# Decoder layer on one core: two of the first batch's head pairs stacked through memory instead of by placement matmuls, and the order of the work around them

## What was changed

Pairs 2 and 3 of batch 0 (slots 1 and 3) are no longer placed by matmuls. Their rows, the odd partitions of the pieces, are stored to memory as soon as they are there (`odd_out`) and loaded into slots 1 and 3 (`odd_load`); their norm rows are copied from norm_pair (`odd_norms`). GpSimd sets those slots to one first. These transfers stand on the queue ahead of the stores of pieces 2 and 3. The transposes of batch 1 use m_ps[0] and m_ps[1], free after the second placement, instead of o_ps, and stand directly behind each other; the first values of batch 0 are moved ahead of the distances of pair 2, and both first projections of batch 1 ahead of the distances of pair 3.

```diff
--- before.py
+++ after.py
@@ -177,6 +177,7 @@
 
         ones_set = sem("ones_set")
         norm_first = sem("norm_first")
+        odd_ld = sem("odd_ld")
         norm1_first = sem("norm1_first")
         norm_pair_set = sem("norm_pair_set")
         const_pool = sem("const_pool")
@@ -320,13 +321,11 @@
             def load(pb, u, first=False):
 
                 c = u // 2
-                if first and u == 2:
-                    sp.wait_ge(ones_set, 2)
                 if not first:
                     sp.wait_ge(a_mm, H * (pb - 1) + HC * (c + 1))
                     sp.wait_ge(z_mm, HC * (pb - 1) + QUAD * (c + 1))
                     sp.wait_ge(b_mm, H * (pb - 1) + HC * (c + 1))
-                sp.wait_ge(piece_st[u], 32 * (pb + c))
+                sp.wait_ge(piece_st[u], 32 * (pb + 1))
                 stack = (k_stack, q_stack)[u % 2]
                 src = piece_dram[cell_of(pb, u)].rearrange("a i (d z h) s -> z (a i d) h s", z=2, h=QUAD)
                 for z in range(2):
@@ -368,7 +367,38 @@
                 load(pb, 3, False)
                 norm_rows(pb, 1)
 
+            def odd_out(u):
+
+                cell = piece_dram[cell_of(0, u)].rearrange("a i p s -> p (a i) s")[1:P:2]
+                sp.wait_ge(piece1, u + 1)
+                sp.dma_start(cell[:, TOP_AT[u], :], piece[1:P:2, u, 0:1, :].bitcast(F32).to_broadcast([HALF, 2, S])).then_inc(piece_st[u], 16)
+                sp.wait_ge(rest_dve, u + 1)
+                sp.dma_start(cell[:, REST_AT[u], :], piece[1:P:2, u, 1:2, :].bitcast(F32)).then_inc(piece_st[u], 16)
+
+            def odd_load(u):
+
+                sp.wait_ge(ones_set, 4)
+                sp.wait_ge(piece_st[u], 32)
+                src = piece_dram[cell_of(0, u)].rearrange("a i (d z h) s -> z (a i d) h s", z=2, h=QUAD)
+                for z in range(2):
+                    sp.dma_start((k_stack, q_stack)[u][HALF * z:HALF * z + NORM, 1:QUAD:2, :].bitcast(F32), src[z][:, 1:QUAD:2, :]).then_inc(odd_ld, 16)
+
+            def odd_norms():
+
+                sp.wait_ge(ones_set, 4)
+                sp.wait_ge(norm_pair_set, 1)
+                for w, stack in enumerate((k_stack, q_stack)):
+                    for i in range(2):
+                        src, at = HALF * i + 32 * w, NORM + 2 * (1 - w) + i
+                        sp.dma_start(stack[at:at + HALF + 1:HALF, 1:QUAD:2, :].bitcast(F32),
+                                     norm_pair[src + 1:src + HC:2, :].bitcast(F32)).then_inc(odd_ld, 16)
+
             rows_in(1)
+            odd_out(0)
+            odd_out(1)
+            odd_norms()
+            odd_load(0)
+            odd_load(1)
             for u in range(2, 4):
                 top_out(0, u)
                 rest_out(0, u)
@@ -401,8 +431,8 @@
                 if close:
                     pe.wait_ge(added, past(4 * (pb - 2) + c + 1))
                 elif pb == 1:
-                    pe.wait_ge(*((norm_rest, 1) if c == 0 else (x_parts, C + 1)))
-                bank = o_ps if pb == 1 else m_ps[c]
+                    pe.wait_ge((placed_act, placed_dve)[c], 2)
+                bank = m_ps[c]
                 for t in range(T):
                     last = tr(bank[:, t * P:(t + 1) * P], x2b[:, T * pb + t, c * P:(c + 1) * P], ident[:])
                 last.then_inc(xT_mm, 1)
@@ -413,9 +443,7 @@
                 high, low = (next_high, next_low) if pb == 1 else (xT_high, xT_low)
                 if u == 0:
                     pe.wait_ge(x_parts, 2 * pb + 2)
-                if pb == 1 and c == 0:
-                    pe.wait_ge((placed_act, placed_dve)[u], QUAD)
-                elif c == 1 and not alone:
+                if c == 1 and not alone:
                     pe.wait_ge(squared, 4 * pb + (evicted or u))
                     pe.wait_ge(rest_dve, 4 * pb + (evicted or u))
                 name = ("wk", "wq")[side]
@@ -497,7 +525,7 @@
             def values(pb, n, first=False):
 
                 if first:
-                    pe.wait_ge(*((x_parts, 2 * C) if n == 0 else (v_act, 1)))
+                    pe.wait_ge(*((norm_rest, 1) if n == 0 else (v_act, 1)))
                 else:
                     pe.wait_ge(gram_act, 3 * pb)
                     pe.wait_ge((rest_dve, norm_rest)[n], (4 * pb + 1, pb + 1)[n])
@@ -561,7 +589,9 @@
                     if not first or c:
                         pe.wait_ge(norm_ld[c], 128 * (b + c))
                         pe.wait_ge(stack_ld[c], 64 * (b + c))
-                if first and p < HC // 2:
+                if first and p == 2:
+                    pe.wait_ge(odd_ld, 16 * 8)
+                if first and p < 2:
                     pe.wait_ge(placed_act, p + 1)
                     pe.wait_ge(placed_dve, p + 1)
                 again = not (first and p == 0)
@@ -773,20 +803,16 @@
             distances(0, 0, True)
             placed(1, 1)
             norms_first(1)
-            placed(2, 0)
             distances(0, 1, True)
-            placed(2, 1)
             x_transposed(1, 0, False)
-            placed(3, 0)
-            distances(0, 2, True)
-            placed(3, 1)
             x_transposed(1, 1, False)
-            distances(0, 3, True)
             pe.wait_ge(w_parts, 3)
             values(0, 0, True)
+            distances(0, 2, True)
             project(1, 0, m_ps[0])
+            project(1, 1, m_ps[1])
+            distances(0, 3, True)
             values(0, 1, True)
-            project(1, 1, m_ps[1])
             attend(0, 0)
             distances(0, 4, True)
             project(1, 2, m_ps[0], evicted=1)
@@ -867,7 +893,7 @@
             def x_transposed(pb, c, following=False):
                 act.wait_ge(xT_mm, 2 * pb + c + 1)
                 if following:
-                    act_fn(next_high[:, c, :], o_ps[:], ACT.Copy).then_inc(xT_act, 1)
+                    act_fn(next_high[:, c, :], m_ps[c][:], ACT.Copy).then_inc(xT_act, 1)
                 else:
                     act.wait_ge(v_mm, 2 * pb)
                     act_fn(xT_high[:, c, :], m_ps[c][:], ACT.Copy).then_inc(xT_act, 1)
@@ -884,9 +910,11 @@
 
                 act.wait_ge(proj_mm, 4 * pb + u + 1)
                 if first == 1:
-                    act.wait_ge(*(((k_placed, q_placed)[u], QUAD) if u < 2 else (piece_st[u], 32)))
+                    if u < 2:
+                        act.wait_ge((k_placed, q_placed)[u], 2)
+                    act.wait_ge(piece_st[u], 32)
                 elif first is None:
-                    act.wait_ge(piece_st[u], 32 * (pb - 1 + u // 2))
+                    act.wait_ge(piece_st[u], 32 * pb)
                 if u % 2 == 1:
                     act_fn(piece[:, u, 0, :], bank[:, 0:S], ACT.Copy, scale=q_scale[:, u // 2:u // 2 + 1]).then_inc(piece1, 1)
                 else:
@@ -956,8 +984,8 @@
             def ctx_transposed(pb, c, first=False):
                 act.wait_ge(cT_mm, 2 * pb + c + 1)
                 if first:
-                    act.wait_ge(k_placed, QUAD)
-                    act.wait_ge(q_placed, QUAD)
+                    act.wait_ge(k_placed, 2)
+                    act.wait_ge(q_placed, 2)
                 else:
                     act.wait_ge(gram_mm, 3 * pb)
                 act_fn(cT_high[:, c, :], m_ps[c][:], ACT.Copy).then_inc(cT_act, 1)
@@ -1060,20 +1088,18 @@
             place(1)
             exps(0, 0)
             norm_1_first(1)
-            place(2)
-            exps(0, 1)
+            exps(0, 1, (0,))
             x_transposed(1, 0, True)
-            place(3)
-            exps(0, 2, (0,))
             x_transposed(1, 1, True)
-            exps(0, 2, (1, 2))
-            exps(0, 3, (0, 1))
+            exps(0, 1, (1, 2))
             act.wait_ge(const_pool, 2)
             values(0, 0, True)
+            exps(0, 2)
             pieces(1, 0, m_ps[0], 1)
+            exps(0, 3, (0, 1))
+            pieces(1, 1, m_ps[1], 1)
             exps(0, 3, (2,))
             values(0, 1, True)
-            pieces(1, 1, m_ps[1], 1)
             exps(0, 4)
             pieces(1, 2, m_ps[0], 1)
             pieces(1, 3, m_ps[1], 1)
@@ -1132,7 +1158,7 @@
             def x_split(pb, c, following=False):
 
                 dve.wait_ge(xT_act, 2 * pb + c + 1)
-                bank, high, low = (o_ps, next_high, next_low) if following else (m_ps[c], xT_high, xT_low)
+                bank, high, low = (m_ps[c], next_high, next_low) if following else (m_ps[c], xT_high, xT_low)
                 nc.vector.tensor_tensor(low[:, c, :], bank[:], high[:, c, :].bitcast(F32), ALU.subtract).then_inc(x_parts, 1)
 
             def w_rest(name, n):
@@ -1435,19 +1461,17 @@
             w_rest("wv", 3)
             norm_rests_first(1)
             clamp(0, 0)
-            place(2)
+            x_split(1, 0, True)
+            x_split(1, 1, True)
             clamp(0, 1)
-            x_split(1, 0, True)
-            place(3)
-            x_split(1, 1, True)
             clamp(0, 2)
             clamp(0, 3)
+            rests(1, 0, m_ps[0])
             clamp(0, 4)
             clamp(0, 5)
```

(5 more changed lines are left out.)

## What the kernel has to compute

```python
# B, S, E, H = 4, 512, 256, 16; D = 16
def attn(q, Wq, Wk, Wv, Wo, gamma):
    qh, kh, vh = heads(q @ Wq), heads(q @ Wk), heads(q @ Wv)
    dist = maximum(sum(qh*qh) - 2 * qh @ kh.T + sum(kh*kh).T, 0)
    scores = where(triu(ones, k=1), exp(-gamma * SCALE * dist), 0)
    return merge(scores @ vh) @ Wo

x = layernorm(x + attn(x, Wq, Wk, Wv, Wo, gamma))
x = layernorm(x + (x + tril(ctx @ ctx.T) @ x))
x = layernorm(x + fp8_fake_quant(x) @ fp8_fake_quant(weight).T + bias)
```

## Baseline

| | |
|---|---|
| median of three runs | 224.17 us |
| profiled execution, its own time | 224.24 us |
| its span | 222.5 us |
| busy: TensorE, VectorE, ScalarE, GpSimd | 201.4, 157.7, 142.0, 116.9 us |
| mean granted TensorE clock | 0.976 |
| first `attend` of batch 0 starts | 37.36 us |
| chain that ended last | PE 64%, DVE 14%, ACT 10%, issue 5%, POOL 5% |

### Its profile

One profiled execution on the slowest core, in us unless ns is written; L12 is line 12 of the kernel. 1 busy time (PEld: TensorE's weight loads), 2 busy tenths in 40 slices (PEclk: granted clock), 3 DMA queues, 4 the chain that ended last, 5 costly groups with the idle time before them and its releaser, 6 DMA issues.

```text
span 222.5 us, 4091 instructions
## 1 busy us (share of the span) xinstructions
PE 201.4 (91%) x1429; PEld 138.8 (62%) x1429; DVE 157.7 (71%) x257; ACT 142.0 (64%) x233; POOL 116.9 (53%) x200
## 2 busy tenths in 40 slices
PE   6999989997999999999999999999999999969730
PEld 6755666756586566656865575668666747754220
DVE  3766774368837978774587968844899646779992
ACT  3787966789477596656766976477782910175073
POOL 7900463226933347636443386365579486341960
PEclk9999979999999999999999999999999999988996
DMA  5629995998992048967960699399300000000037
GB/s 177 222 95 290 174 212 192 281 212 280 175 187 75 3 187 228 200 247 140 156 100 0 239 230 281 115 177 158 58 1 1 3 0 3 0 0 0 0 113 264
DMA packets 16130, 30.46 MB, mean 137 GB/s; under 512 B 1616, under 2 KB 9168, under 8 KB 14768
## 3 DMA queue, kind: packets, MB, share of 16 engines
q1 hardware_dynamic: 15568, 29.70, 53.6%
q10 hardware_dynamic: 544, 0.52, 0.7%
HBM read 16.65 MB, written 13.11 MB: 134 GB/s over the span
## 4 chain that ended last, share of the span: by engine, by line
PE 64%; DVE 14%; ACT 10%; issue 5%; POOL 5%; ACTq 0%; DVEq 0%; POOLq 0%
PE o_ps L599 12%; PE s_ps L555 7%; PE m_ps L425 7%; PE m_ps L613 5%; PE m_ps L656 4%; PE m_ps L510 4%; DVE e_sb L1173 3%; DVE y L1508 2%; POOL e_sb L1568 2%; ACT e_sb L936 2%; PE z_ps L555 2%; PE m_ps L544 2%; PE o_ps L756 2%; PE m_ps L548 2%; PE m_ps L549 2%
## 5 line engine op out<-in xcount | busy, mean ns | idle before, releaser
L1568 POOL TENSOR_SCALAR_AFFINE_SELECT e_sb<-e_sb 128x384 f32<-128x384 f32 x64 | 47.6, 743 | 64.4 <-DVE e_sb L1173 64.4
L1173 DVE TENSOR_SCALAR e_sb<-e_sb,clamp_hi,clamp_lo 128x1280 f32<-128x1280 f32 x64 | 60.4, 979 | 26.0 <-ACT e_sb L936 25.9
L928 ACT ACTIVATE e_sb<-s_ps 128x1024 f32<-128x1024 f32 x32 | 33.1, 1036 | 11.3 <-PE s_ps L555 11.0
L599 PE MATMUL o_ps<-e_sb,v_sb 128*32 128x128 f32 (+3 forms) x512 | 38.4, 436 | 0.8 <-POOL e_sb L1571 0.8
L936 ACT ACTIVATE e_sb<-s_ps 128x1024 f32<-128x1024 f32 x32 | 33.6, 1049 | 0.0
L555 PE MATMUL s_ps<-q_stack,k_stack 52*128 52x512 f32 (+2 forms) x192 | 27.8, 353 | 1.6 <-ACT e_sb L936 1.0
L599 PEld LDWEIGHTS o_ps<-e_sb,v_sb 128*32 128x32 f32 x512 | 15.0, 109 | 21.7 <-issue 16.5
L555 PEld LDWEIGHTS s_ps<-q_stack,k_stack 52*128 52x128 f32 x192 | 18.9, 184 | 12.1 <-issue 7.5
L1571 POOL TENSOR_SCALAR_AFFINE_SELECT e_sb<-e_sb 128x128 f32<-128x128 f32 x64 | 22.7, 355 | 0.0
L555 PE MATMUL z_ps<-q_stack,k_stack 52*128 52x256 f32 x64 | 21.0, 328 | 0.2 <-ACT e_sb L932 0.2
L932 ACT ACTIVATE e_sb<-z_ps 128x512 f32<-128x512 f32 x32 | 19.5, 610 | 0.0
(11 more groups left out here) (249 smaller groups left out, 422.7 us busy)
## 6 DMA issues: line engine op xcount, KB each, us to landing
piece_dram<-piece SPq DMA_DIRECT2D x14, 512.0 KB, 3.2
k_stack<-piece_dram SPq DMA_DIRECT2D x14, 384.0 KB, 5.6
q_stack<-piece_dram SPq DMA_DIRECT2D x14, 384.0 KB, 8.2
piece_dram<-piece SPq DMA_DIRECT2D x14, 256.0 KB, 2.9
x2b<-in_x SPq DMA_DIRECT2D x4, 512.0 KB, 6.2
c_in<-in_ctx SPq DMA_DIRECT2D x4, 512.0 KB, 7.5
out_x<-x2b SPq DMA_DIRECT2D x8, 256.0 KB, 2.1
k_stack<-n_piece SPq DMA_DIRECT2D x28, 8.0 KB
```

The lines of the kernel that those rows point to most:

```text
L599: last = mm(o_ps[32 * q:32 * q + 32, 0:w], v_sb[:, j, head(n), :], e_sb[:, slot, KEY_AT[j]:KEY_AT[j] + w], start=(g % 2 == 0 and j == 3), ...
L928: act_fn(e_sb[:, slot:slot + 2, 0:S], s_ps[0][:].rearrange("p (h s) -> p h s", h=2), ACT.Exp).then_inc(exp_done, 1)
L1173: nc.vector.tensor_scalar(e, e, clamp_hi[:, head(h):head(h) + 1], clamp_lo[:, head(h):head(h) + 1], ALU.min, ALU.max).then_inc(clamped, 1)
L1568: g.affine_select(out=blocks, in_=blocks, compare_op=ALU.is_gt, fill=0.0, base=0, pattern=[[0, 3], [-1, P]], channel_multiplier=1)
```

## Expected

Between 18 and 40 us TensorE and ScalarE take turns; after the change ScalarE is the limit. 224.2 - 3.0 (earlier attention) + 0.8 (clock fall) gives about 222.0 us, range 220.2 to 224.4.

## On the chip

New time over old: 1.019, so slower.

| | before | after |
|---|---|---|
| median, six runs each | 224.21 us | 227.96 us (226.44 to 230.51) |
| ratio to before, 95% interval | | 1.019 (1.0143 to 1.0236) |
| profiled execution: its time, its span | 224.24, 222.5 us | 227.70, 226.0 us |
| first attention of batch 0 starts | 37.36 us | 34.72 us |
| fifth pair's distances start | 39.65 us | 39.41 us |

The kernel became slower by 3.8 us by the medians.

The account below looks back on a forecast made before the run.

Parts of the forecast that it names:

- Twelve matmuls: 18 to 40 us: four placements' matmuls removed, 2.8 us of TensorE; with less ScalarE idling, second values done about 34.2 instead of 37.3.
- The later stages pass on most of the 3 us: After the first attention group: TensorE nearly always busy there, so most of the 3 us gained before it should reach the end.
- The loads of the second half of batch 0's heads: On the transfer queue: issued at 20.31 us before, they slip to about 26 and are due at 36.7.
- A fall of the clock again: TensorE runs out of work at about 31, idles some 3 us; clock falls over part of the attention, costing 0.8 us.
- The way to the other side that was named: Added 1.5 MB crowds the queue; odd loads after 27, second half's after 40, holding TensorE: about 227 us; slower by over 1%: 0.09.
- the odd loads themselves were in time: Before the third distances: odd loads issued by about 18.3 us should land by 22.5, ahead of those distances at about 24.3.

## Afterwards

### Why the prediction was wrong

Forecast was 222.0 us (220.2 to 224.4), faster; measured was 227.96 us, ratio 1.019 (1.0143 to 1.0236).

**The main cause.** The change puts twelve transfers, 1.5 MB, on the one queue ahead of the stores and loads that the fifth pair of batch 0 and then batch 1 depend on. The DMA engines were busy 0.91 of the time from 22 to 62 us before (218 GB/s) and are busy all of it after (1.00, 254 GB/s). What stands behind is late: the last load of the second half is issued at 29.14 instead of 20.31 us, the loads of batch 1's first half at 44.51 and 46.40 instead of 39.95 and 42.18, and batch 1's first distances start at 62.60 instead of 59.10 us. From there to the end both kernels take 163.4 us, so those 3.5 us are the whole loss of the profiled execution. With the eight stores and loads of the odd rows taken out, the kernel took 224.12 us (1.0031). With only the twelve transfers put into the kernel before, it waited 3.29 us for the same rows and took 1.0067 of before (1.0024 to 1.011); by the medians over all runs, 227.44 against 223.74 us, it is 1.0165.

**A second cause.** GpSimd got two more memsets of 0.95 us, and VectorE stood behind them: an operation on 128x2 elements at 10.47 us took 2.44 us instead of 0.21 and ended with the last memset. The work behind it starts more than a microsecond later. The memsets alone, in the kernel before, cost 0.38% (1.0012 to 1.0064). Moved off GpSimd in the kernel after, the ratio went from 1.019 to 1.0074, with intervals that nearly touch; but by the medians over all runs it went only from 1.0167 to 1.0142 (226.94 against 223.76 us). With both, transfers and memsets, in the kernel before the ratio was 1.0237. By the medians over all runs that is 1.0203, about the sum of the transfers alone (1.0165) and the memsets alone (1.0050); by the ratios given above (1.0067 and 1.0038) it is more than the sum. So whether the two costs add or worsen each other is open. The Trainium skill, GPSIMD Engine Reference, section Specifications, says that GpSimd's SBUF interfaces are shared with VectorE, with contention for VectorE instructions in a 2-port mode or with two SBUF inputs. The 2.44 us and their end at 12.91 agree with a shared interface; which mode the operation ran in no run here shows. Not every operation is held: four others of VectorE, at 9.63 to 10.25 us, took 0.16 to 0.19 us each while a memset of GpSimd ran from 9.33 to 11.15.

**Point by point.**

- Twelve matmuls (counted at 2.8 us; in the chain of the kernel before they fill 3.4) and two evictions on ScalarE go away and the new order fills ScalarE's idle time, so that the first attention starts at about 34.2 instead of 37.4 us: right in kind and nearly in size, it started at 34.72, and at 33.22 without the memsets' stall. The removed work and the order by themselves, without the transfers and the stall, gave a ratio of 0.9936 (0.9893 to 0.998; 0.9987 by the medians over all runs).
- The later stages pass on most of the 3 us: this is the step that failed. It held TensorE's busy share for the limit of the later stages. There is a deadline at the end of batch 0, the rows of batch 1, which come through memory and which a lead of TensorE at the first attention does not bring forward. With the odd rows' stores and loads out (the memsets and four small transfers still in), TensorE came to it 2.6 us earlier than before and waited 2.35 us, until 58.84 us, where they had started at 59.10 before. The lead ended there, and the transfers moved the deadline itself to 62.60. The sum of the prediction had no term for either.
- The loads of the second half of batch 0's heads slip from 20.3 to about 26 us and are due at 36.7: wrong in size. The last one was issued at 29.14, because a store issued at 21.87 landed only after 7.25 us, with the odd rows' loads ahead of it (with them taken out, the load that waits for the same store went out at 23.70, 4.0 us after the store was issued); the last norm row landed at 39.37. The prediction named no time for the stores to land; in the kernel before, without the odd rows' transfers ahead of them, it was 2.3 to 3.2 us.
- The added memsets were left out of the sum; they were taken as work of an engine off the path.
- A fall of the clock again, over part of the attention, for 0.8 us: it fell twice, in 40 to 44 us (0.52 to 0.62) and in 54 to 58 us (0.50 to 0.71), not over the attention, and cost 1.3 us in the projections alone (4.30 against 2.98). From the fifth pair to the rows of batch 1 TensorE took 22.6 us (39.41 to 62.04) against 19.5 before. The rows, there at 62.60, were the later of the two by 0.56 us only: had they been in time, this execution would have gained no more than that. That the rows come so late without a fall in this stretch is shown by the kernel before with transfers and memsets added: TensorE stood ready at 60.21 and they came at 62.81. What brings the falls is open: with transposes filling both idle stretches, all but 1.28 us, the clock fell just the same; with the odd transfers out it stood at 1.00 through an idle stretch of 2.17 us; and with no transfer and no added memset it fell twice again.
- The way to the other side that was named, crowding of the queue by 1.5 MB with 227 us, is what happened, though the odd loads themselves were in time (the third distances started at 25.53, released by no transfer) and the harm fell on those behind them.

**What stays open.** How much of each run's time the clock takes: the kernels with the transfers spread from 224 to 231 us between runs, and the kernel with neither transfers nor stall reached 220.31 us once. How far the transfers move the rows of batch 1 also differs: with all twelve transfers, but the ones set by VectorE and not by GpSimd, the one execution with a trace, the fastest of its four, had them at 59.41 us. Spreading the transfers over another queue was not tried. The Trainium skill, DMA: Bandwidth & Descriptors, section Issuing engines are not separate DMA queues, says that all issuing engines end on the same 16 DMA engines and that another one saves only the time of issuing. No run here shows that; if it holds, another queue would leave the bytes as they are.

### What to carry to other kernels

Before work is moved from an engine to memory, read the DMA share of the stretch behind it: at 0.91, as here, little is free, and what is put at the head of the queue can be paid by the last transfer that a deadline hangs on. The share alone does not price it, as it was 1.00 also with all added transfers taken out; the times from issue to landing do. Follow every counter that the engine will wait for up to the next stage, not only the next one; a lead of TensorE is worth something only as far as the data for the next stage is early too. And price the memsets that such a change needs on the engine that runs beside them.

### What was not expected of the hardware

A VectorE operation on 128x2 elements took 0.17 us with GpSimd idle (the kernel without added transfers or GpSimd memsets), and 1.82 to 2.47 us in the six kernels in which large memsets of GpSimd followed each other until about 12.9 us, each time ending within 0.1 us of the last of them. A store of 256 KB landed 7.25 us after its issue with the odd rows' loads ahead of it, 4.0 us without them, and 3.0 us in the kernel before. An 8 KB norm row issued 2.2 us earlier landed only about 0.1 us earlier. The clock fell to about 0.55 for some 3 us where TensorE had been idle for 1.28 us ahead of it, and stayed at 1.00 in another kernel behind an idle stretch of 2.17 us.
